# Gated cross-attention with routed experts: the rank of a routed batch issued behind the product of probabilities and values

**Trace summary.** The page is one execution under the profiler, slowest core; times in us unless marked ns, Lnnn a source line. Parts: engine busy times, 40 slices in busy tenths (PEclk is TensorE's granted clock), DMA queues, the critical chain, the costliest instruction groups (busy, mean ns, idle before and its releaser), DMA issues.

```text
span 591.9 us, 14560 instructions
## 1 busy us (share of the span) xinstructions
PE 565.2 (95%) x4649; PEld 491.3 (83%) x4649; DVE 318.2 (54%) x881; ACT 318.8 (54%) x448; POOL 279.6 (47%) x252
## 2 busy tenths in 40 slices
PE   9999999999789998799999999999999999999995
PEld 8887788778578777688989988898898998898784
DVE  2489898898977665843343343334334334334332
ACT  3697899789736444244444354353444434434442
POOL 3049888788575676543333324323233332333323
PEclk9799999999999999999999999999999999999999
DMA  7665888777332334433323322232342332322422
GB/s 234 206 176 182 288 254 284 239 235 236 101 121 76 76 91 117 133 65 48 65 38 48 51 55 41 50 60 38 48 66 39 47 54 50 44 41 40 60 33 27
DMA packets 52371, 61.49 MB, mean 104 GB/s; under 512 B 7632, under 2 KB 46160, under 8 KB 52304
## 3 DMA queue, kind: packets, MB, share of 16 engines
q1 hardware_dynamic: 34368, 38.15, 21.4%
q0 software_dynamic: 13296, 18.23, 18.1%
q10 hardware_dynamic: 4640, 4.20, 2.1%
HBM read 36.90 MB, written 23.66 MB: 102 GB/s over the span
## 4 chain that ended last, share of the span: by engine, by line
PE 64%; DVE 16%; ACT 6%; issue 4%; DMA 4%; another core or an unknown queue 3%; SPq 1%; POOLq 0%; ACTq 0%; DVEq 0%
PE psum L989 31%; PE psum L1021 19%; PE psum L846 5%; PE psum L998 4%; DMA w_in<-in_W3T 2%; PE psum L890 2%; DVE arena L1424 2%; DMA xa<-in_x 2%; ACT w_hi L708 1%; DVE w_lo L1105 1%; ACT w_hi L744 1%; DVE w_lo L1112 1%; ACT arena L694 1%; PE psum L1007 1%
## 5 line engine op out<-in xcount | busy, mean ns | idle before, releaser
L635 POOL DMA_INDIRECT out<-w_in,id_s x71 | 131.3, 1849 | 237.2 <-ACT w_in L792 115.1
L989 PE MATMUL psum<-arena,w_hi 128*128 128x256 f16 x1408 | 213.2, 274 | 9.4 <-ACT arena L721 3.4
L989 PEld LDWEIGHTS psum<-arena,w_hi 128*128 x1408 | 137.3, 98 | 28.1 <-issue 11.8
L989 PE MATMUL psum<-arena,w_lo 128*128 128x256 f16 x704 | 135.6, 274 | 2.6 <-issue 2.6
L721 ACT ACTIVATE arena<-psum 128x1024 f16<-128x1024 f16 (+1 forms) x39 | 36.9, 947 | 104.5 <-PE psum L890 92.1
L592 POOL DMA_INDIRECT rows_by_expert<-xn2r,slot_i x64 | 73.5, 1148 | 20.9 <-issue 17.6
L1424 DVE SCALAR_TENSOR_TENSOR arena<-psum,h_unit,arena 128x1280 f32<-128x1280 f32 x32 | 49.6, 1551 | 59.2 <-PE psum L989 58.7
L989 PEld LDWEIGHTS psum<-arena,w_lo 128*128 x704 | 69.2, 98 | 11.3 <-issue 3.1
L846 PE MATMUL psum<-arena 128*128 128x264 f32 x256 | 64.8, 398 | 2.9 <-DVE halves L1085 2.2
L1021 PE MATMUL psum<-w_hi,arena 128*128 x396 | 59.0, 273 | 1.0 <-ACT arena L782 1.0
L768 ACT ACTIVATE arena<-psum,w_unscale 64x256 f32<-64x256 f32 x32 | 15.0, 468 | 80.0 <-PE psum L989 80.0
(11 more groups left out here) (194 smaller groups left out, 844.4 us busy)
## 6 DMA issues: line engine op xcount, KB each, us to landing
xa<-rows_by_expert SPq DMA_DIRECT2D x71, 136.0 KB
w_in<-in_W1T SPq DMA_DIRECT2D x8, 704.0 KB
w_in<-in_W2T SPq DMA_DIRECT2D x8, 640.0 KB
w_in<-in_W3T SPq DMA_DIRECT2D x8, 640.0 KB
arena<-in_ctxT SPq DMA_DIRECT2D x16, 256.0 KB
xa<-in_x SPq DMA_DIRECT2D x16, 256.0 KB, 5.8
out<-xa ACTq DMA_DIRECT2D x16, 256.0 KB
out<-w_in,id_s POOLq DMA_INDIRECT x71, 4.0
```

The source lines that it names most:

```text
L635: pool.indirect_dma_start(out=out[:, :], out_offset=bass.IndirectOffsetOnAxis(ap=id_s[:, t8:t8 + 1], axis=0), in_=y_s[:, t8 % 4, :], in_of ...
L989: ins = pe.matmul(flat_ps[:, j * N2:(j + 1) * N2], w12[w_part][:, c, bass.ds(e * (2 * H) + j * P, P)], xg_t[:, k, x_part, c, :], start=(q ...
```

**Old kernel.**

- median of 3 runs: 593.67 us (593.32 to 602.27)
- the profiled execution's own time: 593.61 us
- its span in the profile: 591.9 us
- PE (TensorE) busy: 565.2 us, 95%
- DVE (VectorE) busy: 318.2 us, 54%
- ACT (ScalarE) busy: 318.8 us, 54%
- POOL (GpSimd) busy: 279.6 us, 47%
- mean granted clock of TensorE: 0.99

**Computes.**

```python
x = x + tanh(g_xattn[0]) * xattn(ctx_1024, layernorm(x), wq, wk, wv)   # x, ctx_1024: (16, 256, 256)
x = x + tanh(g_ffn[0]) * ffn(layernorm(x), Wg, W1, W2, W3)             # 8 experts, H = 704

def xattn(q, c, wq, wk, wv):      # q = ctx_1024, c = layernorm(x)
    Q, K, V = c @ wq, q @ wk, q @ wv
    return softmax(Q @ K.T, axis=2) @ V

def ffn(x, Wg, W1, W2, W3):
    scores = x @ Wg.T
    topk_scores, topk_idx = top_k(scores, 2)
    y = (silu(x @ W1.T) * (x @ W2.T)) @ W3.T          # of each expert
    return the sum over the two chosen experts of score * y
```

**Patch.** On TensorE, in each attention step, the call of `values(n - 1)` stands ahead of the rank of the batch routed in step n-1, and the rank behind it. The instructions, their operands and their waits stay the same, and the other engines' programs are not touched.

```diff
@@ -966,11 +966,11 @@
                     ins.then_inc(s_wvg, 1)
                     pe.wait_ge(s_wvg_copied, 1)
                     product(v_ps[:, :, D:D + E], ctx_s[:, k], wv_s[:, :, D:D + E]).then_inc(s_v, 1)
+                if live(n - 1):
+                    values(n - 1)
                 if n - 1 in AT_STEP:
                     pe.wait_ge(s_v_copied, n + 1)
                     rank(AT_STEP[n - 1])
-                if live(n - 1):
-                    values(n - 1)
                 if n == B - 1:
                     pe.wait_ge(s_map, 1)
                     take(0, UNROLL)
```

**Effect.** Slower: a run takes 1.0% more time than it did.

The changed kernel takes 600.12 us (median of 22 runs) against 593.68 us before (22 runs): ratio 1.0104, 95% interval 1.0078 to 1.013, that is 4.6 to 7.7 us slower. The profiled execution took 598.16 us with a span of 596.4 us, 4.5 us more than the span before. Runs of one kernel spread over some 14 us here (588.37 to 602.54 us before), so the stages are compared inside the traces, and the kernels by their ratios.

What follows compares the result with a forecast made beforehand. It took TensorE, VectorE and ScalarE to share the pace in attention steps 3 to 15. Delay of 8.9 us less some 4.5 taken back gave 593.7 + 4.4 = 598.1 us; predicted 598.0, 593.2 to 602.5 in 8 of 10 cases.

Steps and rivals of the forecast that it cites:

- Each rank would release the slots 1.3 us later, 0.6 us where the second half of the values waits for VectorE itself: Attention steps 3 to 15: with values first, VectorE's slots start 1.3 us later, or 0.6 us in the next step examined.
- gross sum of 8.9 us: Attention steps 3 to 15: delay over nine ranks before any is taken back, about five at 1.3 and four at 0.6 us.
- VectorE's idle time ahead of the maxima would take back half, leaving 4.4 us: Attention steps: VectorE's idle 9.1 us over 10 steps absorbs some 4.5 us of the 8.9 us delay.
- attention term of 4.4 us: Net delay of the attention steps, 8.9 us gross less some 4.5 us taken back, added to 593.7 us.
- A delay of VectorE passes on whole: Attention steps: at 108.5 us TensorE and ScalarE were waiting for VectorE, ScalarE for 2.51 us, so its delay reaches them undiminished.
- The wait that the forecast had named: ScalarE's wait for VectorE in the attention steps, 2.51 us at 108.5 us, given as the sign that delays pass on.
- The values cannot be used earlier: Attention steps: values finishing sooner on TensorE gain nothing, since the residual stands behind the slots on VectorE.
- All nine ranks add to the delay, the last step's too: Attention steps 3 to 15: each of nine ranks counts, about five at 1.3 us and four at 0.6 us.
- Nothing in the stage of pairs gives the delay back: Stage of expert pairs: it begins about 4.4 us later and recovers none of that.
- VectorE sets the pace there: Stage of expert pairs: claimed to be bound by VectorE and then TensorE; no size given.

**Why the prediction was right, and where its sum was short.**

The forecast was 598.0 us (593.2 to 602.5) against 593.7 before, and the measured time is 600.12 us, 1.04% slower. The direction holds, and so does the mechanism in the main, though the delay was taken back by another way than was forecast. The sum was about 2 us short.

**Main cause: VectorE stands still for a rank that TensorE now delivers behind the product with the values.** The rank is two small matmuls whose result VectorE's next piece, the slots, needs. In the changed kernel VectorE waits for it in all nine steps that have one, 6.8 us in total, where it never waited before; in single traces the attention steps, from the second to the last maxima, take 131.09 us instead of 127.46. TensorE and ScalarE were busy for as long as before in that stretch (122.69 against 122.54 us, 110.95 both times), so it is idle time that was added. With the same order on TensorE, but VectorE's moments done ahead of the slots, the wait shrank to 0.4 us and the stretch to 127.05 us, and the kernel took 0.9969 of the time before (0.9924 to 1.0014). The move of the slots alone, in the old order, gave 125.84 us in its trace with no measurable change of the time (1.0025, 0.9982 to 1.0069), so up to 1.2 us of the loss can lie in TensorE's order itself and not in the wait. With the rank between the two halves of the product there was no wait, and the stretch took 127.27 us. With the rank later still, behind the four transposes of the next batch, the wait in the stretch was 9.9 us (6.5 in the changed kernel), the stretch 132.43 us, and the time 1.0195. The loss follows the lateness of the rank.

**Step by step.**
- *Each rank would release the slots 1.3 us later, 0.6 us where the second half of the values waits for VectorE itself.* In the step at 98 us the slots start 0.96 us after the maxima, where they had followed at once. Four of the nine waits are 0.96 to 1.16 us and five are 0.31 to 0.71 us, 6.8 us in all. The forecast's gross sum of 8.9 us (five at 1.3 and four at 0.6) was one third too large.
- *VectorE's idle time ahead of the maxima would take back half, leaving 4.4 us.* Between the second and the last maxima 6.5 us of waiting for the rank came in and the stretch grew by 3.63 us, so some 2.9 us were taken back, nearly half. But the idle time named did not do it: the waits ahead of the maxima fell only from 9.1 to 8.8 us (7.5 for TensorE and 1.3 without a named releaser). Most of it is VectorE's own busy time, down by 2.24 us (115.37 to 113.13). In the kernel before, four instructions of VectorE that take about 0.2 us took 1.01 to 1.17 us each while GpSimd ran the low halves of the rows (L612, 1.16 us), and ended with it; in the changed kernel only one did. VectorE, coming later, seems to have missed the rest, which no run tested. So the half was right by luck, and the attention term of 4.4 us came out 0.8 us above what the trace shows.
- *A delay of VectorE passes on whole.* It did in two of the eight steps of the stretch that have a rank: with a wait of 1.16 us each, they took 10.4 us instead of 9.1. The other six grew by 0.14 to 0.41 us, two of them with waits of 1.16 and 0.96 us. The wait that the forecast had named, ScalarE's for the scale of the up-projection weights (L744), did not grow (9.7 and 9.8 us from 40 to 160 us). The delay goes by another: the scale of the down-projection weights stands behind the slots on VectorE. ScalarE's wait for it (L700) rose from 0.4 to 5.1 us, and TensorE now waited 2.4 us for ScalarE's squares of the weights.
- *The values cannot be used earlier.* This held: in the step at 98 us the values were done at 99.74, and VectorE read them at 103.64, behind the slots. The Trainium skill, "PSUM — Partial Sum Buffer", section "Engine vs sequencer instructions", says that VectorE's queue is strictly first in, first out; this case's trace agrees, as the moments behind the slots, which need no rank, started after the 0.96 us and not in them.
- *All nine ranks add to the delay, the last step's too.* In the last step the slots wait 0.31 us, and no loss was measured from it: with values first only in that step, the stretch was 127.03 us and the ratio 0.9985 (0.9937 to 1.0033). With values first in the other eight, the ratio was 1.0079 (1.0032 to 1.0125).
- *Nothing in the stage of pairs gives the delay back.* Nothing did: from the eighth pair on both traces take 331.9 us. That VectorE sets the pace there was not borne out: it was busy 60.57 us of the first 87.79 and TensorE 77.90. The forecast also took the stage for constant. From the first to the eighth pair the changed kernel took 91.32 us against 87.79 in the traces, with a granted clock of 0.98 against 1.00.

**What stays open.** The medians differ by 6.4 us, and the attention steps account for 3.6 us. Where the mean granted clock of a run stayed at 0.991 or more, the changed kernel took 598.20 us (8 runs) and the kernel before 593.65 (19 runs): 4.5 us. The other runs had a lower clock, about as often in either kernel (16 of 24 and 33 of 52), so nothing shows that the change makes it fall; that the rest of the 6.4 us is due to which runs fell into the comparison is likely and not shown. Where the last 0.9 us between 3.6 and 4.5 lie was not found. That the two traces also differ by 4.5 us is chance: 3.6 us in the attention steps and 3.5 in the pairs, less 2.7 at the start, where the trace of the kernel before had the lower clock (0.73 against 1.00).

**What to carry to other kernels.**

When two pieces of work for different readers stand next to each other on one engine, compare when each reader comes for its piece, and not only how long the pieces are: here a 0.2 us rank was moved behind 2.3 us of matmuls whose reader stood later in VectorE's program. A late result costs at most what it comes after its reader: between the halves of the product the rank ended with VectorE's maxima and VectorE did not wait. What the reader waits is not yet what the kernel loses: of 6.5 us of waiting 3.6 reached the end of the attention steps. If a producer must be late, put work that does not need it ahead of the reader; here VectorE's moments took the wait from 6.5 to 0.4 us. Where runs differ by more than the effect, sort them by the granted clock before comparing.

**What the runs showed of the hardware.**

The first seven pairs took 87.8 to 97.5 us in eight traces, with 729 to 732 matmul records each. The granted clock in them went from 1.00 (2.4 GHz throughout) down to 0.93, and TensorE's busy time went up from 77.90 to 85.00 us. How such a fall looks, in the timeline of the changed kernel:

```profile
199.05 0.65 PE L989 MATMUL psum<-arena,w_hi 128*128 128x256 f16 x4 [3.29 <-ACT arena L721]
...
199.92 1.06 PE L989 MATMUL psum<-arena,w_hi 128*128 128x256 f16 x4
...
203.35 0.60 PE L989 MATMUL psum<-arena,w_hi 128*128 128x256 f16 x4
```
```profile
199.00:203.00 4.00, 3.95 (x21) 2.93 (x22) 3.69 (x10) 1.54 (x2) 1.69 (x1) 0.57 0.21 32
```

TensorE stood idle for 3.29 us. The first four matmuls behind the gap took 0.65 us, those at 199.92 took 1.06 us and those at 203.35 again 0.60; the granted clock from 199 to 203 us was 0.57, most of it at the lower level of 1.2 GHz. This wait of TensorE so cost more than its length. By the Trainium skill, "TensorE: Matmul & The Clock Gate", section "HAM oscillation — how this bites in real kernels", waits of TensorE for its data between bursts of matmuls throttle the array, and the next burst starts at the lower clock; this trace agrees that the clock falls after the gap, but here the burst's first 0.65 us still ran at the higher level. What made TensorE and ScalarE wait in these pairs was not found: the view of waits names another core or an unknown queue for ScalarE's longest waits.

VectorE seems to have been held up by GpSimd: four times in the attention steps of the kernel before, one that takes about 0.2 us elsewhere took 1.01 to 1.17 us and ended within 0.05 us of GpSimd's L612.
